# Self attention in a Trainium2 transformer kernel: scores two steps on issued ahead of a step's transposes, and their maxima ahead of the copy

## The chip, the cores and the metric

The kernel runs on one core of one Trainium2 chip. The metric is device time in microseconds (us) of one execution, and the time given for a kernel is the median of its runs. TensorE (PE) has 128 by 128 cells and writes to PSUM, which has eight banks; VectorE (DVE), ScalarE (ACT) and GpSimd (POOL) read PSUM and SBUF; SyncE (SP) issues the DMAs.

## The reference

The reference is a network of four layers on x of 4 batches, 256 rows and 256 features. Each layer has a cross attention and a feed-forward part, all with their own weights. The part that matters here is the self attention at the head of the feed-forward part of layer 2 (16 heads of 16 features, causal mask):

```python
q, k, v = (h @ wq + bq), (h @ wk + bk), (h @ wv + bv)   # h = rms norm of x
q, k = rope(q), rope(k)
p = softmax(q @ k.T / sqrt(16) + causal_mask)           # per batch and head
x = x + (p @ v) @ wo
```

After it come a router with 8 experts and the experts' products, which end the layer. The excerpt is a paraphrase: the kernel has to give the whole network's output in f32.

## The kernel before

One program with one instruction list for each engine; engines meet only in semaphores. The stage of the change is `pe_self`, `act_self` and `dve_self`, which stand in `pe_pre2`, `act_pre2` and `dve_pre2` behind the projections (`pe_qkv` and its partners) and ahead of the layer's experts (`ffn(2)`).

The work is cut into 32 steps, t = 0 to 31 (`sa_part`, L2093). A step has four of the 16 heads in it. Eight steps belong to a batch: four for the first 128 queries, with 128 keys (short steps, t mod 8 = 0 to 3), and then four for the last 128 queries, with 256 keys (long steps, t mod 8 = 4 to 7). So `SA_OF_Q` is 4, and four steps make one block of queries. A step goes through the engines like this:

- **S(t)**, scores, PE: `pe_scores` (L2222), two mask products (L2232) and six score products (L2242) into banks 0 and 1 (t even) or 4 and 5 (t odd). It waits for the exponentials of step t-2, which read the same banks.
- **M(t)**, maxima, DVE: `dve_maxima` (L2102), one reduction of both banks (L2106).
- **E(t)**, exponentials, ACT: four activations with the maxima as bias (L2337), from the score banks into `sa_p[t % 2]`.
- **T(t)**, transposes, PE: `turned` in `pe_self` (L2249), four (short) or eight (long) transposes (L2259) of `sa_p` into banks 2 and 3. There is one pair of these banks, so T(t) waits for the copy of step t-1 (semaphore `pt`) and for E(t) (semaphore `p`).
- **C(t)**, copy, DVE: `turned` in `dve_self` (L2348), banks 2 and 3 to SBUF (L2353).
- **V(t)**, values, PE: `values` (L2263), every second step, for the two steps t and t+1 (L2276).

Besides, for each block of queries: the reciprocals of the sums and their spreading on DVE (L2359, L2360, at t mod 4 = 3, ahead of C), their transposes on PE (`sums_transposed`, L2284, at t mod 4 = 0), their copy on ACT (`sums_evacuated`, L2329, after E of t mod 4 = 1), the normalising product on DVE (L2367, t mod 4 = 2), the output projection on PE (`project`, L2290, t mod 4 = 3) and the addition to x on DVE (`added`, L2373 to L2375, t mod 4 = 0 from t = 8). `dve_normed` (L1899) prepares a later block at t mod 4 = 1.

**W**, filler products: `pe_warm` (L303, L306) issues products whose result nobody reads, into bank 2. Since that bank holds transposes, W stands behind the wait for the copy of step t-1: three of them at t mod 4 = 2, and four at t = 1 and at t = 4.

The order on each engine is written out by hand in three loops over t (PE L2295, ACT L2331, DVE L2389). `SA_AHEAD` is 2: the scores of t+2 are issued in step t. Before the change the order of a step is, on PE, wait, W, T(t), S(t+2), V(t-2) and the block's own work; on DVE, reciprocals, C(t), M(t+2) and the block's own work.

Of the kernel before, what the change touches and what calls it, by code (L numbers as in the profile page):

```python
# [92 lines left out]
def build(nc, d, out):  # L93
    ctx = ExitStack()
    with ctx:
# [2150 lines left out]
        def pe_self():  # L2246
            pe, s = nc.tensor, pre[2]

            def turned(t):  # L2249
                b, q, j0, keys = sa_part(t)  # L2250
                if t:
                    pe.wait_ge(s.pt, t)
                    if t % SA_OF_Q == 2 or t in (1, 4):
                        pe_warm(3 if t % SA_OF_Q == 2 else 4, 2)
                pe.wait_ge(s.p, t + 1)
                for e in range(2):
                    for a in range(2):
                        for k in range(q + 1):
                            ins = pe.transpose(PS[:, 2 + e, (a * (q + 1) + k) * P:(a * (q + 1) + k + 1) * P],  # L2259
                                               sa_p[:, t % 2, e, a * keys + k * P:a * keys + (k + 1) * P], ident[:])  # L2260
                ins.then_inc(s.pt_ps, 1)

            def values(t):  # L2263

                b, q, j0, keys = sa_part(t)
                bq = t // SA_OF_Q
                pe.wait_ge(s.pt, t + 2)
                if j0 == 0:
                    pe.wait_ge(s.v, b + 1)
                    if bq >= 2:  # L2270
                        pe.wait_ge(s.x2, bq - 1)
                for a in range(2):
                    for k in range(q + 1):
                        for j in range(j0, j0 + 4):
                            out_ps = PS[32 * (j % 4):32 * (j % 4) + 32, 6 + q, (j // 4) * P:(j // 4 + 1) * P]
                            ins = pe.matmul(out_ps, sa_vm[b][:, k, j, a, :, :].rearrange("p e c -> p (e c)"),  # L2276
                                            turned_part(t + (j - j0) // 2)[:, j % 2, (a * (q + 1) + k) * P:(a * (q + 1) + k + 1) * P],
                                            start=(a == 0 and k == 0), stop=(a == 1 and k == q))
                ins.then_inc(s.pv, 2)

            def sums_transposed(bq):
                pe.wait_ge(s.one, bq + 1)
                for g in range(G):
                    ins = pe.transpose(PS[:, 6 + bq % QT, D + g * P:D + (g + 1) * P], sa_one[:, g * P:(g + 1) * P], ident[:])  # L2284
                ins.then_inc(s.oneT_ps, 1)

            def project(bq):
                pe.wait_ge(s.o, bq + 1)
                for g in range(G):
                    ins = pe.matmul(PS[:, 6 + bq % QT, 0:D], sa_oT[:, bq % QT, g, :], p2_wo[:, g, :], start=(g == 0), stop=(g == G - 1))  # L2290
                ins.then_inc(s.y_ps, 1)

            for t in range(1, SA_AHEAD):
                pe_scores(t)
            for t in range(SA_STEPS):  # L2295
                turned(t)
                if t + SA_AHEAD < SA_STEPS:
                    pe_scores(t + SA_AHEAD)
                if t and t % 2 == 0:
                    values(t - 2)  # L2300
                if t and t % SA_OF_Q == 0:
                    sums_transposed(t // SA_OF_Q - 1)
                if t >= SA_OF_Q and t % SA_OF_Q == 3:
                    project(t // SA_OF_Q - 1)
            values(SA_STEPS - 2)
            sums_transposed(B * QT - 1)
            pe_warm(6, 2)
            project(B * QT - 1)
# [15 lines left out]
        def act_self():  # L2324
            act, s = nc.scalar, pre[2]

            def sums_evacuated(bq):
                act.wait_ge(s.oneT_ps, bq + 1)
                act.activation(sa_oneT, PS[:, 6 + bq % QT, D:2 * D], ACT.Copy).then_inc(s.oneT, 1)  # L2329

            for t in range(SA_STEPS):  # L2331
                b, q, j0, keys = sa_part(t)
                act.wait_ge(s.mx, t + 1)
                for e in range(2):
                    for a in range(2):
                        h = 2 * (j0 + e) + a
                        ins = act.activation(sa_p[:, t % 2, e, a * keys:(a + 1) * keys],  # L2337
                                             PS[:, score_banks(t), a * keys:(a + 1) * keys][:, e, :], ACT.Exp,
                                             bias=p2_negmax[:, t % 2, e, a:a + 1], accum_out=small[:, q, 1, h:h + 1])
                ins.then_inc(s.p, 1)  # L2340
                if t > SA_OF_Q and t % SA_OF_Q == 1:
                    sums_evacuated(t // SA_OF_Q - 1)
            sums_evacuated(B * QT - 1)

        def dve_self(me):
            dve, s = nc.vector, pre[2]

            def turned(t):  # L2348
                cols = 2 * sa_part(t)[3]
                dve.wait_ge(s.pt_ps, t + 1)  # L2350
                if t >= 4:
                    dve.wait_ge(s.pv, t - 3)
                dve.tensor_copy(turned_part(t)[:, :, 0:cols], PS[:, 2:4, 0:cols]).then_inc(s.pt, 1)  # L2353

            def reciprocals(bq):
                dve.wait_ge(s.p, SA_OF_Q * (bq + 1))
                if bq:
                    dve.wait_ge(s.oneT_ps, bq)
                me.link(dve, dve.reciprocal(small[:, bq % QT, 2, :], small[:, bq % QT, 1, :]))  # L2359
                dve.tensor_copy(sa_one.rearrange("p (h c) -> p h c", h=H), over(small[:, bq % QT, 2, :], 2, HD)).then_inc(s.one, 1)  # L2360

            def normalised(bq):
                dve.wait_ge(s.oneT, bq + 1)
                dve.wait_ge(s.pv, SA_OF_Q * (bq + 1))
                if bq >= QT:
                    dve.wait_ge(s.y_ps, bq - 1)
                dve.tensor_tensor(sa_oT[:, bq % QT, :, :].rearrange("p g c -> p (g c)"), PS[:, 6 + bq % QT, 0:D], sa_oneT,  # L2367
                                  ALU.mult).then_inc(s.o, 1)

            def added(bq):  # L2370
                dve.wait_ge(s.y_ps, bq + 1)
                dve.wait_ge(ln.xn, 5 * NT + bq + 1)
                me.link(dve, dve.tensor_tensor(xn[:, bq, :], xn[:, bq, :], PS[:, 6 + bq % QT, 0:D], ALU.add))  # L2373
                dve.tensor_tensor(x[:, bq, :], x[:, bq, :], xn[:, bq, :], ALU.add).then_inc(s.x2, 1)
                ins = dve.scalar_tensor_tensor(p2_junk, xn[:, bq, :], 1.0, xn[:, bq, :], ALU.mult, ALU.mult,  # L2375
                                               accum_out=p2_ssq[:, bq:bq + 1])
                me.link(dve, ins)

            def mean_squares(part):
                at = slice(norm_part(part).start, norm_part(part).stop)  # L2380
                dve.tensor_scalar(rms_e[:, at], p2_ssq[:, at], 1.0 / D, RMS_EPS, ALU.mult, ALU.add).then_inc(s.ssq, 1)

            def tokens(tiles):
                for i in tiles:
                    dve.tensor_scalar(z[:, i, :], xn[:, i, :], rms_r[:, i:i + 1], None, ALU.mult).then_inc(s.z2, 1)

            for t in range(1, SA_AHEAD):
                dve_maxima(t)
            for t in range(SA_STEPS):  # L2389
                if t % SA_OF_Q == SA_OF_Q - 1:  # L2390
                    reciprocals(t // SA_OF_Q)
                turned(t)
                if t + SA_AHEAD < SA_STEPS:
                    dve_maxima(t + SA_AHEAD)
                if t % SA_OF_Q == 1:
                    dve_normed(5, t // SA_OF_Q)
                if t >= SA_OF_Q and t % SA_OF_Q == 2:
                    normalised(t // SA_OF_Q - 1)
                if t >= 2 * SA_OF_Q and t % SA_OF_Q == 0:
                    added(t // SA_OF_Q - 2)  # L2400
            mean_squares(0)
            added(B * QT - 2)
            dve.wait_ge(s.rr, 1)
            tokens(range(4))
            normalised(B * QT - 1)
            tokens(range(4, NT - QT))
            added(B * QT - 1)
            mean_squares(1)
            dve_parts(s.h, lambda k: p2_n2s[:, k:k + 1], s.low, (0, 1))
            dve.wait_ge(s.rr, 2)  # L2410
            tokens(norm_part(1))
            dve_parts(s.h, lambda k: p2_n2s[:, k:k + 1], s.low, (2, 3))
# [299 lines left out]
```

## Time and profile before

| | us |
|---|---|
| median of 3 runs | 1247.73 |
| lowest and highest | 1245.5 and 1248.54 |
| the profiled execution, its own time | 1244.87 |
| its span, first to last instruction | 1242.8 |

In the profiled execution the time around the span is 1244.87 - 1242.8 = 2.07 us. TensorE is busy for 1179.6 us of the span, VectorE for 917.5, ScalarE for 505.3 and GpSimd for 393.2. The self attention stands at 742 to 834 us. In the rows below, times are from the start of the span. A row of the timeline merges instructions of one line that follow each other; its second number runs from the start of the first to the end of the last. Products on PE are pipelined: the next one's start comes before the last one's end, so PE's pace is read from start to start.

### The profile page before, as it was taken

To read this page: it belongs to the slowest core of one execution; us is meant where nothing else is said; L and a number is where in the kernel's file an instruction comes from. 1 tells how busy PE (TensorE), PEld (TensorE's weight loads), DVE (VectorE), ACT (ScalarE), POOL (GpSimd) and SP (SyncE) were. 2 spreads that over 40 slices of the span, in tenths; PEclk is the share of its full clock that TensorE was granted. 3 is DMA by queue.
4 is the path that set the end of the run, shared out by engine and by line. 5 is a ranking of instruction groups with operands and counts; after the bars stand their busy time and mean duration, and the time that the engine had idled before them with its cause. 6 is when DMAs were issued, how large, how long until landed. Compare 5 with 4: busy or idle time off the path is not lost.

```text
span 1242.8 us, 21905 instructions
## 1 busy us (share of the span) xinstructions
PE 1179.6 (95%) x8530; PEld 768.3 (62%) x8559; DVE 917.5 (74%) x1718; ACT 505.3 (41%) x1141; POOL 393.2 (32%) x397
## 2 busy tenths in 40 slices
PE   6999999999999999999999989899999988999998
PEld 3664658999745555555766745564566665455556
DVE  3777976677677777778757798887866577777766
ACT  3523360111224333334453336653434353555553
POOL 1540215656305333334003330001534052433330
PEclk9999999999999999999999999999999999999999
DMA  4040141000065344443240000002532100533431
GB/s 150 2 161 22 49 148 39 1 1 2 5 218 161 119 119 119 116 117 105 94 150 1 3 15 1 2 1 60 168 128 92 61 19 1 151 113 113 123 119 56
DMA packets 41542, 97.18 MB, mean 78 GB/s; under 512 B 5446, under 2 KB 18246, under 8 KB 39392
## 3 DMA queue, kind: packets, MB, share of 16 engines
q1 hardware_dynamic: 41440, 95.79, 24.4%
q8 instruction: 68, 1.11, 0.4%
q14 instruction: 34, 0.28, 0.1%
HBM read 94.35 MB, written 1.42 MB: 77 GB/s over the span
## 4 chain that ended last, share of the span: by engine, by line
PE 76%; DVE 15%; issue 3%; ACT 3%; DMA 2%; POOL 1%; SPq 0%; DVEq 0%; ACTq 0%; POOLq 0%
PE PS L1461 9%; PE PS L1463 9%; PE PS L1462 9%; PE PS L1508 5%; PE PS L1510 5%; PE PS L1509 5%; PE PS L1074 3%; PE PS L1092 2%; PE PS L1271 2%; PE PS L306 2%; PE PS L1060 2%; PE PS L1062 2%; PE PS L1061 2%; PE PS L2259 1%; DVE small L577 1%
## 5 line engine op out<-in xcount | busy, mean ns | idle before, releaser
L1718 POOL TENSOR_TENSOR arena<-arena,m_g 128x512 f32<-128x512 f32 x142 | 196.7, 1406 | 351.6 <-DMA m_g<-gate_rows 344.1
L1461 PE MATMUL PS<-arena 128*128 128x512 f16 x608 | 230.7, 379 | 3.0 <-DVE arena L1656 2.4
L1462 PE MATMUL PS<-arena 128*128 128x512 f16 x608 | 230.7, 379 | 0.0
L1463 PE MATMUL PS<-arena 128*128 128x512 f16 x608 | 230.6, 379 | 0.0
L1508 PE MATMUL PS<-arena 128*128 128x256 f16 x608 | 166.3, 274 | 6.6 <-DVE arena L1671 5.0
L1510 PE MATMUL PS<-arena 128*128 128x256 f16 x608 | 166.3, 274 | 0.0
L1509 PE MATMUL PS<-arena 128*128 128x256 f16 x608 | 166.2, 273 | 0.0
L1611 ACT ACTIVATE arena<-PS 128x512 f32<-128x512 f32 x112 | 66.8, 597 | 226.6 <-PE PS L1463 219.9
L1659 DVE SCALAR_TENSOR_TENSOR arena<-arena,PS 128x512 f32<-128x512 f32 x112 | 76.8, 685 | 77.1 <-ACT arena L1611 75.9
L1671 DVE TENSOR_TENSOR arena<-arena 128x512 f16<-128x512 f32 x142 | 128.5, 909 | 2.2 <-ACT arena L1622 1.8
L1463 PEld LDWEIGHTS PS<-arena 128*128 128x128 f16 x608 | 59.5, 98 | 71.9 <-issue 0.3
L1461 PEld LDWEIGHTS PS<-arena 128*128 128x128 f16 x608 | 59.5, 98 | 63.8 <-DVE arena L1656 3.4
L1462 PEld LDWEIGHTS PS<-arena 128*128 128x128 f16 x608 | 59.5, 98 | 57.9 <-issue 0.2
L1145 POOL TENSOR_TENSOR arena<-arena 128x256 f32<-128x256 f32 x96 | 67.6, 726 | 79.4 <-DVE arena L1175 79.3
L1622 ACT ACTIVATE arena<-arena 128x512 f16<-128x512 f32 x142 | 87.0, 618 | 2.9 <-PE PS L1510 2.9
L1662 DVE TENSOR_TENSOR arena<-arena,PS 128x512 f32<-128x512 f32 x112 | 77.0, 687 | 12.6 <-DVE arena L1659 0.9
L1552 DVE SCALAR_TENSOR_TENSOR arena<-w_stage,arena 128x512 f16<-128x512 f32 x80 | 78.9, 988 | 6.3 <-ACT arena L1547 6.3
L1508 PEld LDWEIGHTS PS<-arena 128*128 128x128 f16 x608 | 59.5, 98 | 36.4 <-issue 8.8
L1509 PEld LDWEIGHTS PS<-arena 128*128 128x128 f16 x608 | 59.6, 98 | 16.9
L306 PE MATMUL PS<-causal_b,ident_b 128*128 128x512 bf16 x246 | 60.0, 379 | 7.2 <-DVE arena L2353 5.7
L1510 PEld LDWEIGHTS PS<-arena 128*128 128x128 f16 x608 | 59.6, 98 | 7.1
L2337 ACT ACTIVATE arena<-PS,arena 128x128 f32<-128x128 f32 (+1 forms) x128 | 52.0, 420 | 21.7 <-DVE arena L2106 21.5
(282 smaller groups left out, 2223.1 us busy)
## 6 DMA issues: line engine op xcount, KB each, us to landing
w_stage<-in_up SPq DMA_DIRECT2D x80, 256.0 KB, 3.0
m_g<-gate_rows SPq DMA_DIRECT2D x70, 256.0 KB, 4.1
arena<-in_heads SPq DMA_DIRECT2D x16, 1088.0 KB, 5.3
w_stage<-in_down SPq DMA_DIRECT2D x80, 128.0 KB, 2.1
m_g<-gate_rows SPq DMA_DIRECT2D x17, 512.0 KB, 4.0
m_g<-gate_rows SPq DMA_DIRECT2D x6, 448.0 KB, 3.9
m_g<-gate_rows SPq DMA_DIRECT2D x6, 384.0 KB, 4.1
m_g<-gate_rows SPq DMA_DIRECT2D x6, 320.0 KB, 4.1
```

What stands on the lines that cost most here:

```text
L306: nc.tensor.matmul(PS[:, free, :], ident_b[:], mask_lat, start=True, stop=True)
L1461: pe.matmul(to, w_hi, x_hi, start=(k == 0), stop=False)
L1462: pe.matmul(to, w_lo, x_hi, start=False, stop=False)
L1463: ins = pe.matmul(to, w_hi, x_lo, start=False, stop=(k == KT - 1))
L1508: pe.matmul(to, h_hi, w_hi, start=(c == 0 and i % 2 == 0), stop=False)
L1509: pe.matmul(to, h_hi, w_lo, start=False, stop=False)
L1510: ins = pe.matmul(to, h_lo, w_hi, start=False, stop=(last and i % 2 == 1))
L1552: nc.vector.scalar_tensor_tensor(up_w[:, c % 2, 1, :], up_in[:, c % 2, :], SPLIT, up_w[:, c % 2, 0, :], ALU.mult, ALU.subtract).then_inc(s ...
L1622: act.activation(hid_part(n, 0, st), m_b[:, st % PRODUCTS, :], ACT.Copy).then_inc(s.hi, 1)
L1662: dve.tensor_tensor(m_b[:, st % PRODUCTS, :], a, u_ps, ALU.mult).then_inc(s.prod, 1)
L1671: dve.tensor_tensor(hid_part(n, 1, st), m_b[:, st % PRODUCTS, :], hid_part(n, 0, st), ALU.subtract).then_inc(s.lo, 1)
L1718: pool.tensor_tensor(p, p, m_g[:, st // 2 % 2, st % 2, :], ALU.mult).then_inc(s.c, 1)
```

## The change

PE issues S(t+2) before T(t) in place of behind it, and DVE issues M(t+2) before the reciprocals and C(t). The filler products keep their place at the head of the step with their wait for the copy of t-1, now ahead of S(t+2). Since S(t+2) no longer stands behind T(t), nothing else keeps E(t+2) from writing over the half of `sa_p` that T(t) reads: ACT gets a wait for it.

```diff
 PE, turned(t)
                 if t:
                     pe.wait_ge(s.pt, t)
-                    if t % SA_OF_Q == 2 or t in (1, 4):
-                        pe_warm(3 if t % SA_OF_Q == 2 else 4, 2)
                 pe.wait_ge(s.p, t + 1)
 PE, the loop
             for t in range(SA_STEPS):
-                turned(t)
+                if t % SA_OF_Q == 2 or t in (1, 4):
+                    pe.wait_ge(s.pt, t)
+                    pe_warm(3 if t % SA_OF_Q == 2 else 4, 2)
                 if t + SA_AHEAD < SA_STEPS:
                     pe_scores(t + SA_AHEAD)
+                turned(t)
                 if t and t % 2 == 0:
                     values(t - 2)
 ACT, the loop
                 act.wait_ge(s.mx, t + 1)
+                if t >= 2:
+                    act.wait_ge(s.pt_ps, t - 1)
 DVE, the loop
             for t in range(SA_STEPS):
+                if t + SA_AHEAD < SA_STEPS:
+                    dve_maxima(t + SA_AHEAD)
                 if t % SA_OF_Q == SA_OF_Q - 1:
                     reciprocals(t // SA_OF_Q)
                 turned(t)
-                if t + SA_AHEAD < SA_STEPS:
-                    dve_maxima(t + SA_AHEAD)
```

## Rows read from the trace of the kernel before

**Rows 1.** The page: busy time, share of the span and instructions of each engine.
```profile
PE 1179.6 (95%) x8530; PEld 768.3 (62%) x8559; DVE 917.5 (74%) x1718; ACT 505.3 (41%) x1141; POOL 393.2 (32%) x397
```

**Rows 2.** The windows view, 742 to 834 us: length, engines' busy us, clock, DMA.
```profile
742.00:834.00 92.00, 83.50 (x917) 52.11 (x927) 79.22 (x135) 58.34 (x267) 0.98 (x1) 1.00 0.01 2
```

**Rows 3.** Waits, 742 to 834 us: who waited, us in total, times, longest.
```profile
ACT arena L2337 <- DVE arena L2106: 21.5, 20, 1.6
...
PE PS L306 <- DVE arena L2353: 5.7, 10, 1.1
```

**Rows 4.** The chain that ended last: start, us; E(12), and T(28) two batches on.
```profile
776.49 1.94 ACT arena L2337 x8
...
821.45 1.08 PE PS L2259 x8
```

**Rows 5.** Timeline of DVE: start, length; C9, reciprocals, C11, addition, C13, M15, C17, M19.
```profile
772.11 0.69 DVE L2353 COPY arena<-PS 128x512 f32<-128x512 f32 x1
...
776.70 0.24 DVE L2359 RECIPROCAL small<-small 128x16 f32<-128x16 f32 x1
...
777.18 0.68 DVE L2353 COPY arena<-PS 128x512 f32<-128x512 f32 x1
...
781.94 0.41 DVE L2373 TENSOR_TENSOR xn<-xn,PS 128x256 f32<-128x256 f32 x1
...
783.18 1.22 DVE L2353 COPY arena<-PS 128x1024 f32<-128x1024 f32 x1
784.32 1.21 DVE L2106 TENSOR_REDUCE arena<-PS 128x4 f32<-128x1024 f32 x1
...
793.55 0.69 DVE L2353 COPY arena<-PS 128x512 f32<-128x512 f32 x1
794.15 0.68 DVE L2106 TENSOR_REDUCE arena<-PS 128x4 f32<-128x512 f32 x1
```

**Rows 6.** Timeline of PE: projection, T12, S14 (two rows), V10, T13, T17, S19 (two rows).
```profile
777.26 1.03 PE L2290 MATMUL PS<-arena 128*128 128x256 f32 x4
778.56 1.06 PE L2259 MATMUL PS<-ident,arena 128*128 128x128 f32 x8 [0.27 <-ACT arena L2337]
779.56 0.82 PE L2242 MATMUL PS<-arena 32*128 32x512 f16 x6
780.31 0.39 PE L2232 MATMUL PS<-causal_b,ident_b 128*128 128x256 bf16 x2
780.63 0.64 PE L2276 MATMUL PS<-arena 128*32 128x128 f32 x16
...
781.48 1.04 PE L2259 MATMUL PS<-ident,arena 128*128 128x128 f32 x8
...
792.85 0.60 PE L2259 MATMUL PS<-ident,arena 128*128 128x128 f32 x4
793.29 0.38 PE L2232 MATMUL PS<-causal_b,ident_b 128*128 128x256 bf16 x2
793.61 0.50 PE L2242 MATMUL PS<-arena 32*128 32x256 f16 x6
```

**Rows 7.** Timeline, first steps: T0, C0, W of step 1, C1, T3, C5.
```profile
748.26 0.66 PE L2259 MATMUL PS<-ident,arena 128*128 128x128 f32 x4
...
748.98 0.68 DVE L2353 COPY arena<-PS 128x512 f32<-128x512 f32 x1
...
749.72 1.04 PE L306 MATMUL PS<-causal_b,ident_b 128*128 128x512 bf16 x4 [0.15 <-DVE arena L2353]
...
751.35 0.69 DVE L2353 COPY arena<-PS 128x512 f32<-128x512 f32 x1 [1.05 <-PE PS L2259]
...
754.94 0.66 PE L2259 MATMUL PS<-ident,arena 128*128 128x128 f32 x4
...
761.74 1.23 DVE L2353 COPY arena<-PS 128x1024 f32<-128x1024 f32 x1 [0.54 <-PE PS L2259]
```

**Rows 8.** Waits of PE in the whole span: us in total, times, longest.
```profile
PE PS L1508 <- DVE arena L1671: 5.0, 8, 2.6
```

## The prediction

> **What bounds the kernel now.** I read the page first: PE is busy for 95% of the span and no other engine for more than 74% [rows 1], so time is gained or lost where PE stands still. The windows view then gives the stage of the change, 742 to 834 us: 92 us long, PE busy for 83.5 of them and VectorE for 79.2, at full clock (granted 1.00, the 2.4 GHz level) [rows 2]. Two engines are nearly full there, and 8.5 us of standing PE is all that a new order could give. The waits say who waits for whom: ScalarE waits 21.5 us for the maxima, which costs nothing in itself, while PE's longest sum, 5.7 us in 10 times, is W waiting for the copy C [rows 3]. The chain shows the other place where PE stands: E(12) starts at 776.49 and T(12) at 778.56, so T follows the start of a long E after 2.07 us, 0.27 us of them idle on PE [rows 4, 6]. Eight steps take one period, and the periods repeat: T(12) stands at 778.56 and T(28), two batches on, at 821.45, so a period is 21.44 us [rows 4, 6].
>
> **Prices.** From start to next start, or to the start of the consumer:
> - S on PE: long, 779.56 to 780.70, 1.14 until M can start 0.04 later (1.07 until PE goes on); short, 793.29 to 794.11, 0.82 [rows 6].
> - M and C on VectorE: long 1.14 each until the next instruction (783.18 to 784.32), short 0.60 (793.55 to 794.15); the end of a C lies 1.22 or 0.69 after its start [rows 5]. PE answers 0.06 us later, as W at 749.72 does to C(0), which ends at 749.66 [rows 7].
> - Addition to x: 781.94 to 783.18, 1.24. Reciprocals and spreading: 776.70 to 777.18, 0.48 [rows 5].
> - W of four: 1.04 us from the first start to the last end, of which 0.38 is the length of one product (as long as the same-sized ones elsewhere), so 0.22 each and 0.88 for four [rows 7].
>
> **The change, as a walk through the queues.** No instruction is added but ScalarE's wait, and no DMA moves (SP and POOL aren't touched). What changes is who stands behind whom. E(t+2) can begin without T(t) having been issued ahead of S(t+2): that loop (E, T, S, M, E) loses T. But C(t-1), for which W, T(t) and the banks wait, now stands on VectorE behind M(t+1), and M(t+1) waits for S(t+1). Before, C(t-1) ran while PE did S(t+1). After, PE does S(t+1) and T(t-1), and then has nothing: behind T(t-1) comes W, which needs C(t-1), and S(t+2), whose inputs are there, is queued behind W. I follow this from one W-wait to the next, measured at the end of the copy that releases it: C1, C5, C9, C13 and so on.
>
> *Short to long (C9 to C13).* Before: C9 ends at 772.80, C13 at 784.40, 11.60 us [rows 5]. After: from C9's end to the start of S(14), PE does W, S12, T10, V8, S13, T11 and the projection. These are the instructions that now fill it from C9's end until the projection is over, 777.26 + 0.97 = 778.23 (0.97 is its length of 1.03 less an overlap of 0.06, about that of S), so 5.43 us [rows 5, 6]. S14 adds 1.14, then VectorE is full: 0.04, M14 1.14, C12 1.14, addition 1.24, M15 1.14 (S15 is ready by then: 0.07 before S14's end PE goes on, and T 1.00, V10 and sums 0.85, S15 1.14 put its end 2.9 us after S14's, while M15 begins 3.56 after it), C13 1.22. Sum 5.43 + 1.14 + 0.04 + 1.14 + 1.14 + 1.24 + 1.14 + 1.22 = 12.49. **Loss 0.89 us.**
>
> *Long to short (C13 to C17).* Before: 784.40 to 794.24, 9.84 us [rows 5]. PE is full from C13's end to the start of T17 at 792.85, 8.45 us [rows 6]. After, the same instructions stand there in another order, then S19 0.82, 0.04, M19 0.60, C17 0.69: 10.60. **Loss 0.76 us.** The path over VectorE ties with it: S18 ends at about 6.8 (8.45 less T16, V14 and the sums, which I estimate from rows 6 at 1.7), and 0.04, M18 0.60, C16 0.60 and the addition 1.24 make 9.28, while M19 is due at 9.31.
>
> *The first copies.* C0 stood at 748.98; after, S2 takes T0's place at 748.26, ends 0.82 later, then 0.04 and M2 0.60, so C0 starts at 749.72: loss 0.74 [rows 7]. W of four, S3 and M3 follow, 0.06 + 0.88 + 0.82 + 0.04 + 0.60 = 2.40 from C0's end to C1's start; C0's end is 750.41, so C1 starts at 752.81 in place of 751.35 [rows 7]: loss 1.46 so far.
>
> *C1 to C5.* Before: 752.04 to 762.97, 10.93 us [rows 7]. After: C1's end to T3's old place, 754.94, is 2.90 us of PE (W, S4, T2, V0); then S5 1.14, 0.04, M5 1.14, reciprocals 0.48, C3 0.69, 0.06, W of four 0.88, S6 1.14. Now T4, V2, the sums and S7: -0.07 + 1.00 + 0.85 + 1.14 = 2.92; then 0.04, M7 1.14, C5 1.22. Sum 13.79, **loss 2.86 us.** This is the one place where S, M, reciprocals, C and W stand strictly in a row.
>
> *Sum.* To C1 1.46; to C5 2.86; C5 to C9 as long-to-short 0.76 (the addition that is missing there is on the path that isn't taken); C9 to C29 three times 0.89 and twice 0.76, 4.19. Together 9.3. Behind C29 there are no more S and M; what is left (T, C, T, C, V) took a wait for E(31) before, which is gone since E(31) has long ended: between 0 and a gain of 0.3 (the idle of T12), I take 0.2. So **+9.1 us**. What comes after the stage is PE's dense work on the experts, which begins that much later; it has no clock of its own, so I let nothing be given back. The profiled execution stood at 1244.87 us and the median at 1247.73. The sum is a difference and goes on either: 1254.0 for the profile, **1256.8 us** for the median, 0.73% slower. ScalarE's new wait costs nothing: T(t) is issued just behind S(t+2), and M(t+2) takes as long as T(t); were that cover gone, E would start up to 1.00 later, and it has slack, since PE asks for E(14) only at S16.
>
> **A rule against the row.** PE's longest idle stretches, before W14, W22 and W30, grow to some 2.1 us (12.49 less 5.43 to S14's start and, behind it, 1.07 for S14, 1.00, 0.85, 1.07 and 1.00 for T12, V10 with the sums, S15 and T13). PE's longest wait for an operand of the experts is 2.6 us now, in another stage, and in the stage here the granted clock is 1.00 [rows 8, 2]. The sum therefore has no term for the clock. The Trainium skill, "TensorE: Matmul & The Clock Gate", section "Part 1: The HAM clock gate", says that an idle PE falls to 1.2 GHz; by that rule the time would be the 1265 to 1282 us of the third rival. These rows show no fall to set beside it.
>
> **The rivals.**
> 1. *Faster.* The place is the wait E to T and the wait C to W. If what held each W was in truth the loop over the exponentials, taking T out of it shortens a long pair of steps from 2.07 + 1.00 + 1.14 + 1.22 to the same without 1.00, and PE's idle time shrinks. For it: the 21.5 us that ScalarE waits for the maxima [rows 3]. Against it: at W, PE waits for C and not for E. It decides only from the point at which PE has work as long as a C between T(t-1) and W, and the steps ahead of W (t mod 4 = 1) have none: V comes at even t, the projection at t mod 4 = 3. Its gain is between 0 and 8.5 us [rows 2]; in the middle, 1243.5. The Trainium skill, "Perfetto Trace Analysis", section "Optimization Strategy", speaks for it: find the gaps of the engine that should be full and make what they wait for start sooner. Chance 0.07.
> 2. *No difference.* The stage gets longer only by the repeated losses of some halves, or PE's bound is loose enough that half the walk isn't seen: under 3.7 us, about 1249.5. For it: each loss per half period is under 1 us, and VectorE's and PE's paths tie in places. Against it: the first five steps lose 4.3 us in a row that has no slack. That the change in effect does nothing belongs here too. Chance 0.08.
> 3. *Clock.* The waits before W14, W22 and W30 make the granted clock fall to the 1.2 GHz level. The 8.45 us of full PE behind each would at most double: one fall 1265, three 1282. For it: the waits are twice as long as any in the stage now. Against it: rows 8. Chance 0.05.
>
> **How the numbers follow.** Forecast 0.80, rivals 0.07, 0.08, 0.05. A measurement of this kernel tells about 0.3% (3.7 us) from no change. So slower 0.85, same 0.08, faster 0.07. Own range of the forecast: the two halves are good to 0.2 us each (1.2 us in all), the first steps to 1 us, and the runs before spread over 3 us. That makes 1252 to 1261, and holds most of the 0.80.
>
> **What the profile would show.** Right: C13 follows M15 and M15 the addition without a gap; PE idle before W14 of 1.9 to 2.4 us, before W18 of about 1.0; T12 to T28 46.2 us instead of 42.9; C5 starting near 766.1 in place of 761.7; waits of W for C near 15 us in sum; clock 1.00 throughout; stage about 101 us. Wrong: ScalarE's waits for the maxima fall and PE's idle does not grow (rival 1), or a granted clock under 1 in the stage (rival 3).

## The result and the profile after

The changed kernel takes 1259.12 us (median of 6 runs, 1256.19 to 1262.34) against 1246.03 us (6 runs): a ratio of 1.0105, 95% interval 1.009 to 1.012, or 13.1 us slower. Forecast were 1256.8 us and 9.1 us of loss, from the 1247.73 us of the first three runs of before; three more runs bring that median to 1246.03.

The profiled execution of the changed kernel took 1262.34 us with a span of 1260.6; it is the slowest of the six, so its 17.8 us over the old span overstate the loss. The page, busy time and clock in 40 slices:

```profile
PE 1187.9 (94%) x8530; PEld 772.3 (61%) x8559; DVE 914.5 (73%) x1718; ACT 505.0 (40%) x1141; POOL 393.6 (31%) x397
...
PEclk9999999999999999999999999999999999899999
```

VectorE's and ScalarE's busy times are within 3 us of those of before [rows 1]; PE did no more instructions but shows 8 us more, since some ran at a lower clock. From S(1) to V(30) the stage took 99.28 us; the same stretch of the kernel before is shown below it (windows view: length, busy PE, weight loads, DVE, ACT, POOL, granted clock):

```profile
748.00:847.28 99.28, 83.13 (x859) 51.31 (x867) 73.03 (x120) 54.94 (x256) 0.00 (x0) 0.95 0.01 1
```

```profile
747.52:832.92 85.40, 77.98 (x858) 49.02 (x867) 73.14 (x120) 55.64 (x256) 0.00 (x0) 1.00 0.01 2
```

So 13.9 of the 17.8 us are in the stage, 0.5 ahead of it (748.00 against 747.52, in code that is the same) and 3.4 behind it. The waits in the stage, which answer to rows 3:

```profile
PE PS L306 <- DVE arena L2356: 15.7, 10, 2.4
ACT arena L2340 <- DVE arena L2106: 13.4, 13, 2.3
ACT arena L2340 <- PE PS L2257: 12.6, 6, 3.9
DVE arena L2106 <- PE PS L2242: 10.8, 14, 2.4
```

W's wait for the copy (L2356 is the old L2353) grew by 10.0 us, from 5.7 to 15.7, in the same ten places. ScalarE waits less for the maxima, as the change wants, and is none the better for it: E(t) now waits for T(t-2), the new wait (L2257 is the old L2259). That wait costs nothing, as forecast: in the changed kernel's stage neither PE nor VectorE waits for ScalarE at all. The queue on VectorE that releases W(14), timeline:

```profile
785.20 1.22 DVE L2106 TENSOR_REDUCE arena<-PS 128x4 f32<-128x1024 f32 x1
786.34 1.21 DVE L2356 COPY arena<-PS 128x1024 f32<-128x1024 f32 x1
787.47 0.41 DVE L2376 TENSOR_TENSOR xn<-xn,PS 128x256 f32<-128x256 f32 x1
...
788.72 1.22 DVE L2106 TENSOR_REDUCE arena<-PS 128x4 f32<-128x1024 f32 x1
789.86 1.21 DVE L2356 COPY arena<-PS 128x1024 f32<-128x1024 f32 x1
```

M14, C12, the addition, M15 and C13 follow each other without a gap, and C13 ends at 791.07. On PE, T(13) ends and nothing follows until it:

```profile
788.10 1.04 PE L2257 MATMUL PS<-ident,arena 128*128 128x128 f32 x8
791.36 0.59 PE L306 MATMUL PS<-causal_b,ident_b 128*128 128x512 bf16 x2 [2.22 <-DVE arena L2356]
...
811.34 1.04 PE L2257 MATMUL PS<-ident,arena 128*128 128x128 f32 x8
814.79 1.06 PE L306 MATMUL PS<-causal_b,ident_b 128*128 128x512 bf16 x2 [2.41 <-DVE arena L2356]
815.64 0.63 PE L2232 MATMUL PS<-causal_b,ident_b 128*128 128x256 bf16 x2
...
818.86 1.94 PE L2274 MATMUL PS<-arena 128*32 128x128 f32 x32
```

C13 ends 1.93 us after T(13) does; the idle time in the row is longer because the record of one of the three W is missing. The last rows are the same place one period later. There two W take 1.06 us in place of 0.59 and V(20) 1.94 in place of 1.08. The windows view says why (the clock is the third number from the end):

```profile
811.00:814.00 3.00, 1.38 (x12) 1.02 (x10) 2.93 (x6) 2.44 (x11) 0.00 (x0) 1.00 0.00 0
814.00:815.00 1.00, 0.21 (x1) 0.28 (x3) 0.65 (x2) 1.00 (x6) 0.00 (x0) 0.54 0.00 0
815.00:820.00 5.00, 5.00 (x42) 3.22 (x44) 1.73 (x2) 1.14 (x8) 0.00 (x0) 0.50 0.00 0
820.00:821.00 1.00, 1.00 (x18) 0.46 (x10) 0.52 (x2) 0.53 (x4) 0.00 (x0) 0.54 0.00 0
821.00:824.00 3.00, 3.00 (x28) 2.12 (x26) 2.28 (x4) 1.26 (x7) 0.00 (x0) 1.00 0.00 0
```

In the wait before W(22) the granted clock fell to 0.50, the 1.2 GHz level, at about 814.1, when PE had done nothing since 812.38, and it rose again some 7 us later. It is what the Trainium skill, "TensorE: Matmul & The Clock Gate", section "Part 1: The HAM clock gate", says of an idle PE, and the trace agrees for this place. Yet the three waits are of one length: from the end of T to the end of the copy it is 1.93 us before W(14), 1.95 before W(22) and 1.94 before W(30). (The 2.22 and 2.41 us of the rows differ because the missing W is twice as long at the lower clock.) The first brought no fall, the second one, and in the third case the clock fell at about 841.4, with PE at work again:

```profile
837.58 1.04 PE L2257 MATMUL PS<-ident,arena 128*128 128x128 f32 x8
840.85 0.59 PE L306 MATMUL PS<-causal_b,ident_b 128*128 128x512 bf16 x2 [2.23 <-DVE arena L2356]
841.28 1.80 PE L2257 MATMUL PS<-ident,arena 128*128 128x128 f32 x8
```

So such a wait makes a fall possible and not certain.

All kernels below are compared from one end of a copy to the next, read from VectorE's timeline, in us. "Stage" is S(1) to V(30), the clock its granted clock.

| kernel | C0-C1 | C1-C5 | C5-C9 | C9-C13 | C13-C17 | C17-C21 | C21-C25 | C25-C29 | stage | clock |
|---|---|---|---|---|---|---|---|---|---|---|
| before | 2.38 | 10.93 | 9.83 | 11.60 | 9.84 | 11.62 | 9.82 | 11.61 | 85.40 | 1.00 |
| changed | 3.07 | 13.84 | 10.89 | 12.37 | 10.88 | 12.38 | 13.85 | 12.38 | 99.28 | 0.95 |
| e1 | 3.06 | 12.55 | 10.99 | 13.08 | 10.99 | 13.09 | 10.99 | 13.07 | 96.33 | 1.00 |
| e2 | 3.52 | 22.71 | 15.87 | 19.14 | 15.86 | 21.34 | 15.87 | 19.43 | 144.07 | 0.79 |
| e3 | 3.20 | 11.82 | 10.07 | 11.99 | 10.08 | 12.00 | 10.08 | 12.00 | 89.61 | 1.00 |
| e4 | 3.07 | 13.85 | 11.16 | 12.80 | 10.88 | 12.80 | 10.87 | 12.79 | 96.61 | 1.00 |
| e5 | 2.45 | 11.71 | 10.05 | 11.34 | 10.04 | 11.33 | 10.05 | 11.34 | 86.07 | 1.00 |
| e6 | 3.07 | 13.85 | 10.88 | 12.39 | 10.87 | 12.38 | 10.88 | 12.37 | 95.07 | 1.00 |
| e7 | 2.44 | 10.40 | 9.70 | 11.67 | 9.70 | 11.67 | 9.71 | 11.68 | 84.74 | 1.00 |
| e8 | 2.39 | 10.39 | 9.47 | 11.39 | 9.47 | 11.41 | 9.47 | 11.39 | 84.30 | 0.98 |
| e9 | 2.39 | 10.38 | 9.65 | 11.39 | 9.48 | 11.39 | 9.47 | 11.39 | 83.32 | 1.00 |
| e10 | 3.37 | 12.19 | 9.47 | 10.69 | 9.49 | 10.68 | 9.48 | 10.69 | 83.84 | 0.96 |

The falls stand out in it: C21 to C25 of the changed kernel is 13.85 where its like is 10.88 (2.97 us), and the end, C29 to V(30), is 6.72 us where e6 has 5.48 (1.24 us).

### The profile page after: what moved, and what is told of

It is laid out like the page before. It is cut to its first block, busy times and chain, and to the rows that moved or that the text cites. A ratio compares the mean times of both kernels' runs of the same rounds, so it can differ in the third digit from the quotient of the medians.

```text
span 1260.6 us, 21951 instructions
## 1 busy us (share of the span) xinstructions
PE 1187.9 (94%) x8530; PEld 772.3 (61%) x8559; DVE 914.5 (73%) x1718; ACT 505.0 (40%) x1141; POOL 393.6 (31%) x397
## 4 chain that ended last, share of the span: by engine, by line
PE 76%; DVE 15%; issue 4%; ACT 2%; DMA 2%; POOL 1%; SPq 0%; DVEq 0%; ACTq 0%; POOLq 0%
PE PS L1461 9%; PE PS L1463 9%; PE PS L1462 9%; PE PS L1508 5%; PE PS L1510 5%; PE PS L1509 5%; PE PS L1074 3%; PE PS L1092 2%; PE PS L306 2%; PE PS L1271 2%; PE PS L1060 2%; PE PS L1062 2%; PE PS L1061 2%; PE PS L2242 1%; DVE small L577 1%
## 5 line engine op out<-in xcount | busy, mean ns | idle before, releaser
L306 PE MATMUL PS<-causal_b,ident_b 128*128 128x512 bf16 x246 | 60.9, 383 | 17.4 <-DVE arena L2356 15.7
```

Source lines behind the costliest of these rows:

```text
L306: nc.tensor.matmul(PS[:, free, :], ident_b[:], mask_lat, start=True, stop=True)
```

## The experiments

**e1: PE's new order, VectorE's old one.**

```diff
 VectorE, against the changed kernel
-                if t + SA_AHEAD < SA_STEPS:
-                    dve_maxima(t + SA_AHEAD)
                 if t % SA_OF_Q == SA_OF_Q - 1:
                     reciprocals(t // SA_OF_Q)
                 turned(t)
+                if t + SA_AHEAD < SA_STEPS:
+                    dve_maxima(t + SA_AHEAD)
```

> PE issues S(t+2) before T(t) as in the changed kernel, VectorE keeps its old order C(t), M(t+2). Theory of the queues (C is late for W because it stands behind what was put ahead of it): C(t-1) no longer stands behind M(t+1), but T(t-1) now stands behind S(t+1), so C is late by S in place of M. Walked with the same prices: C1 1.3 us later than before, C1 to C5 1.7 us longer, short to long 0.8, long to short 0.7; in all +7 us over before (1.006), and PE idle before W14 of about 2 us, so the clock may fall there as in the changed kernel and add 3 us for each fall. Rival (it is the place of M on VectorE alone that costs): +0 to +2 us, PE idle before W14 of about 1 us.

1257.44 us, ratio 1.0096 (1.0075 to 1.0117), or some 12 us where 7 were expected; the stage is 10.9 us longer, at clock 1.00. The rival is out, and the theory holds in kind: C is late behind S as it is behind M. Its size doesn't: C1 to C5 lost 1.6 us for 1.7, but the repeated halves lost 1.2 and 1.5 where 0.7 and 0.8 were expected. The changed kernel without its falls loses 9.7 (e6 below), so with PE's new order the new order on VectorE is rather a help. PE's waits in the stage show where: beside W's there is one for ScalarE that the changed kernel doesn't have.

```profile
PE PS L306 <- DVE arena L2356: 12.4, 9, 2.2
PE PS L306 <- ACT arena L2340: 1.5, 1, 1.5
PE PS L2242 <- ACT arena L2340: 1.5, 3, 0.5
```

**e2: VectorE's new order, PE's old one** (the VectorE part of the change's diff alone, on the kernel before).

> VectorE issues M(t+2) before C(t), PE keeps its old order W, T(t), S(t+2). Theory of the queues: C(t) now waits for M(t+2), which waits for S(t+2), which stands behind T(t): every step runs T, S, M, C in a row. Short to long 14.9 us in place of 11.6, in all +20 to +40 us over before, with falls of the clock on top. Rival (the two halves of the change are independent, each with about half of the loss): +3 to +6 us.

One run: 1304.88 us, some 59 over before, stage 58.7 us longer. PE's waits in the stage:

```profile
PE PS L306 <- DVE arena L2353: 22.1, 10, 2.9
PE PS L2259 <- DVE arena L2353: 19.8, 17, 1.5
```

C waits for M, M for S, S stands behind T, T waits for the last C: the steps run in a row. The direction was right and the rival is out; the size lies above the range expected, at a clock of 0.79, and this run can't say how much of it is the order and how much the clock. The two halves of the change are no two halves of the loss: PE's alone costs the stage 10.9 us, both together 9.7, and VectorE's alone 58.7.

**e3: W and its wait back behind S.**

```diff
 PE, against the changed kernel
             for t in range(SA_STEPS):
-                if t % SA_OF_Q == 2 or t in (1, 4):
-                    pe.wait_ge(s.pt, t)
-                    pe_warm(3 if t % SA_OF_Q == 2 else 4, 2)
                 if t + SA_AHEAD < SA_STEPS:
                     pe_scores(t + SA_AHEAD)
                 turned(t)          # with W behind its wait for pt, as before
```

> The changed kernel with the wait for the copy and W moved behind S(t+2), to where they stood: PE does S(t+2), waits for C(t-1), W, T(t). Theory of the queues: S fills part of PE's wait, but S(t+2) now comes to wait for E(t), which on ScalarE stands behind the copy of the sums at t mod 4 = 2; walked, C1 is 1.6 us later than before, C1 to C5 0.7 longer, short to long 0.9 longer, long to short nothing. In all +4 to +5 us (1.0035), clock 1.00 in the stage. Rival (the loss is only that S stands behind W): within 1 us of before.

1250.92 us, ratio 1.0048 (1.0029 to 1.0067); stage +4.2 us, clock 1.00 in it. The rival's 1 us is out, and the sum is near the walk's, but in part by luck: C1 came 1.6 us later as walked and C1 to C5 took 0.9 more for 0.7, while short to long took 0.4 more for 0.9 and long to short 0.2 more for nothing. S fills part of the wait, and then a new one shows, S for the exponentials:

```profile
PE PS L306 <- DVE arena L2355: 5.8, 5, 2.2
PE PS L2232 <- ACT arena L2339: 2.0, 4, 1.0
PE PS L2242 <- ACT arena L2339: 1.9, 3, 0.6
```

**e4 and e6: filler in the wait**, so that PE is busy ahead of W.

```diff
 PE, against the changed kernel
             for t in range(SA_STEPS):
+                if t % SA_OF_Q == 2 or t == 4:
+                    pe.wait_ge(s.p, t + 1)
+                    pe_warm({2: 3, 4: 4, 6: 7}[t % 8], score_banks(t).start)   # e6: {2: 1, 4: 4, 6: 5}
                 if t % SA_OF_Q == 2 or t in (1, 4):
```

> The changed kernel with more filler products ahead of the wait for the copy (3 at t mod 8 = 2, 4 at t = 4, 7 at t mod 8 = 6), written to the score banks of t+2 once E(t) has read them, in time in which PE stands idle. The theory that what the forecast lacked (13.1 measured against 9.1) is the clock: granted clock 1.00 in the whole stage, stage times as walked, +9 to +10 us over before (1.0075), that is 3 to 4 us less than the changed kernel. Rival (the walk itself is 4 us short, the clock costs nothing): no faster than the changed kernel, 1.0105 or more.

> e4 again with fewer filler products, so that they end before the copy does (1 at t mod 8 = 2, 4 at t = 4, 5 at t mod 8 = 6). Theory (falls of the clock are what the changed kernel loses in the stage beyond the walk): the stage, S1 to V30, takes 95 us (85.4 before, 99.3 changed), clock 1.00 in it; in all +10 to +11 us over before. Rival (walk short, clock free): stage 99 us.

e4: 1258.41 us, ratio 1.0101 (1.0082 to 1.012). The clock is 1.00 in the stage, but the 3 to 4 us under the changed kernel did not come: its filler ended after the copy and cost 0.4 us in each short-to-long half. e6 mends that: all its copies come at the changed kernel's pace, and no half shows a fall (S(1) to V(30)):

```profile
745.97:841.04 95.07, 87.51 (x894) 50.85 (x894) 73.02 (x120) 55.05 (x256) 0.00 (x0) 1.00 0.01 2
```

95.07 us against 99.28: the 4.2 us between them are the two falls of 2.97 and 1.24. The clean order costs 95.07 - 85.40 = 9.7 us. In whole time e6 is 1256.4 us, ratio 1.0095 (1.0074 to 1.0116): 2.7 us under the changed kernel by the medians and 1.2 by the ratios, with intervals that overlap. So this stands on the two traces, which differ by the falls and nothing else in the pace of the copies. That the filler is what kept the clock up is not shown: e1, with waits of up to 2.2 us and no such filler, has no fall in its stage either.

**e5: the new order only where no W follows.** Steps 0 to 3 and all t mod 4 = 1 keep the old order.

```diff
 PE, against the changed kernel (VectorE alike: M first only if not old)
+                old = t < SA_OF_Q or t % SA_OF_Q == 1
...
+                if old:
+                    turned(t)
                 if t + SA_AHEAD < SA_STEPS:
                     pe_scores(t + SA_AHEAD)
-                turned(t)
+                if not old:
+                    turned(t)
```

> The changed kernel with the old order of both engines kept in the steps t = 0 to 3 and in every step t mod 4 = 1, the step ahead of a wait for the copy with W; all other steps in the new order. Theory of the queues: only where a wait follows does it matter that C stands behind M and T behind S. C1 as before, C1 to C5 0.7 us longer than before, short to long 0.2 to 0.4 shorter, long to short as before: in all within 1 us of before, granted clock 1.00 in the stage. Rival (the new order costs wherever it stands, in three steps of four here): +4 us or more.

1247.5 against 1245.14 us, ratio 1.0016 (1.0004 to 1.0028), so some 2 us in whole time where under 1 was expected; stage 86.07 us, +0.7, at clock 1.00; short to long 0.27 us shorter than before, C1 to C5 0.8 longer, long to short 0.2 longer. 21 of the 32 steps in the new order cost the stage next to nothing, and the rival's 4 us are out: the loss is in the steps ahead of W and in the first four.

**e7 and e8: no W at all**, in the old order and in the new one. Both leave out only the 32 filler products of the stage; the sums of the network are whole.

> The kernel before, without the 32 filler products W of the stage. If the clock holds, the 0.65 us of each W leaves the path: short to long 11.0 in place of 11.6, long to short 9.0 in place of 9.8 (VectorE becomes the bound), 7 us faster in all (0.9945). If the clock falls where PE idles without W, each fall gives back 1.5 to 3 us: with four or more falls the kernel is no faster than before.

> The changed kernel without W and its wait ahead of S. Theory of the queues: no wait for the copy stands ahead of S(t+2) any more; like e3 with 0.65 us less for each W: 2 us under before if the clock holds, slower than before if it falls three times or more. Rival (C behind M costs by itself, with W or without): +6 us or more at a clock of 1.00 in the stage.

e7: ratio 1.0017 (1.0001 to 1.0033). My expectation of 7 us was wrong, and not for the clock, which held in the profiled run: the stage is only 0.7 us shorter. Taking W out uncovered the loop over the exponentials, T waiting for E, in the kernel before and in e7:

```profile
PE PS L2259 <- ACT arena L2337: 1.3, 4, 0.5
```

```profile
PE PS L2257 <- ACT arena L2335: 8.4, 13, 1.2
```

So that loop is real, and W had stood in front of it. The clock counts in the other runs: the mean clock of e7's twelve is 0.995 by the median, that of before's 29 beside them 0.999. At 1.000 e7 takes 1242.79 to 1243.92 us (three runs), at 0.990 1254.99. So W does hold the clock up. e8, where T is out of the loop, has the stage at 84.30 us (one fall in it) and 1242.77 us by the median against 1245.14; the ratio is 0.9998 (0.998 to 1.0017), since its runs spread from 1239.86 to 1252.67. The four stages make a square: old order 85.40 with W and 84.74 without; new order 95.07 (e6) with and 84.30 without. W costs 0.7 us in the old order and 10.8 in the new one (near 12, if e8's fall is taken out: its end, C29 to V(30), is 6.02 us where e9's is 4.88).

**e9: filler that waits for what S waits for.** e8 with

```diff
+                if t % 8 == 6:
+                    pe.wait_ge(s.p, t + 1)
+                    pe_warm(3, score_banks(t).start)
                 if t + SA_AHEAD < SA_STEPS:
                     pe_scores(t + SA_AHEAD)
```

> e8 (new order, no W behind the wait for the copy) with three filler products at t mod 8 = 6, 12 in all in place of 32, ahead of S(t+2) and into its own banks, in the 2 us in which PE waits there. Theory of the queues: what cost in the changed kernel is that W's wait for C stands ahead of S; here the filler waits for E(t) only, as S does. Stage S1 to V30 82.7 us with a granted clock of 1.00 (85.4 before, 84.3 in e8 with one fall), in all 2 to 3.5 us under before (0.998), and fewer slow runs than e8 had. Rival (any filler ahead of S costs what it did in the changed kernel): 87 us or more.

Stage 83.32 us at clock 1.00, so these 12 filler products ahead of S cost next to nothing where they don't wait for the copy; what 32 would cost there no run shows. In whole time 1244.42 against 1245.12, ratio 0.9998 (0.9983 to 1.0013): the 2 to 3.5 us expected can't be seen, and runs with a low mean clock (0.991, 1248.94 us) are still among the twelve.

**e10: ScalarE's copy of the sums one step later.**

```diff
 ScalarE, against e9
-                if t > SA_OF_Q and t % SA_OF_Q == 1:
+                if t > SA_OF_Q and t % SA_OF_Q == 2:
                     sums_evacuated(t // SA_OF_Q - 1)
```

> e9 with ScalarE's copy of the sums moved from behind E(t) at t mod 4 = 1 to behind E(t) at t mod 4 = 2, so that E(10), E(14) and so on don't stand behind a copy that waits for PE. Theory: PE's wait of 0.64 us ahead of S(t+2) at t mod 8 = 2 goes, 0.6 us less in each short-to-long half: stage 80.5 us, 4 to 6 us under before (0.996). Rival (VectorE is the bound of the stage without W): stage as in e9, 82.7 us.

1241.38 us against 1245.12, ratio 0.9973 (0.996 to 0.9987), the one version whose interval lies below the kernel before, by 0.3% where 0.4% was expected. Short to long went from 11.39 to 10.69, the 0.7 us of PE's wait before S(12), S(20) and S(28); in e9 that row is

```profile
771.93 0.82 PE L2242 MATMUL PS<-arena 32*128 32x512 f16 x6 [0.64 <-ACT arena L2340]
```

and in e10 S(12) follows without a wait:

```profile
773.46 0.66 PE L2257 MATMUL PS<-ident,arena 128*128 128x128 f32 x4
774.04 0.82 PE L2242 MATMUL PS<-arena 32*128 32x512 f16 x6
```

Its stage of 83.84 us holds a fall in the first steps (C0 to C5 takes 2.8 us more than in e9), without which it would be near 81.0, against 80.5 expected. That fall came in a wait of 0.98 us, which e9 has too, without a fall. Whether the kernel before, in the old order, would gain as much from ScalarE's later copy was not run. Moving the copy is what the Trainium skill, "Perfetto Trace Analysis", section "Optimization Strategy", asks for, to make what a gap waits for start sooner, and here the trace agrees: the gap of 0.64 us went.

## Why the prediction was right or wrong

- **The mechanism: right.** C(t-1) behind M(t+1), with S queued behind W: W's waits grew from 5.7 to 15.7 us where about 15 were named. e5 shows the place, e3 that S behind W is a part of it, and e7 with e8 that the order costs only together with W.
- **The walk: right to 0.6 us.** To C1 1.45 (0.76 at C0 and 0.69 behind it) for 1.46; C1 to C5 2.91 for 2.86; short to long 0.77 for 0.89; long to short 1.04 to 1.06 for 0.76; the end -0.15 for -0.2 (e6). Sum in the stage 9.7 for 9.1. The long-to-short half was mis-sized: from C13's end to S(19) PE's work took 8.67 us in the new order (791.07 to 799.74) and not the 8.45 of the old one, and M began 0.11 after S and not 0.04. PE's idle time before W(14) was 2.22 as shown, about 2.0 with a W whose record is missing, for 1.9 to 2.4. T12 to T28 took 49.5 us for 46.2, of which 2.97 are the fall.
- **The step that failed: "The sum therefore has no term for the clock".** It rested on a misreading. I set PE's longest wait of another stage, 2.6 us [rows 8], against the clock of the stage of the change, 1.00, where the clock behind that very wait was the one to read. The trace of before has a fall right behind it (timeline, then windows):

```profile
1076.93 0.38 PE L1463 MATMUL PS<-arena 128*128 128x512 f16 x1
1079.88 0.27 PE L1508 MATMUL PS<-arena 128*128 128x256 f16 x1 [2.57 <-DVE arena L1671]
```

```profile
1077.00:1080.00 3.00, 0.43 (x4) 0.14 (x3) 3.00 (x3) 0.97 (x2) 3.00 (x3) 1.00 0.39 137
1080.00:1081.00 1.00, 1.00 (x7) 0.70 (x6) 1.00 (x2) 0.63 (x2) 1.00 (x2) 0.52 0.57 139
1081.00:1083.00 2.00, 2.00 (x9) 1.20 (x8) 2.00 (x2) 0.52 (x1) 1.54 (x1) 0.50 0.97 278
```

  So "these rows show no fall to set beside it" holds for the rows and not for the trace they were taken from: PE's longest wait was followed by a fall, while one of 2.37 us, some 20 us ahead of it, was not. In the changed kernel the waits of 2 us came, and two of three brought one. Rival 3 (chance 0.05) so holds beside the forecast and not in its place, but at a price far below mine: I doubled the 8.45 us of PE work behind a fall, and the falls gave 2.97 and 1.24 us. The first lasted some 7 us and the second 3.4, and ScalarE and VectorE hide part of either. That the time still lies within 1252 to 1261 owes something to luck: a loss of 13.1 us is four over the sum, and the range was that wide for other reasons.
- **Rival 1** (faster) was out for this kernel, but the loop that it names is there; with W gone it is what counts (e7's 8.4 us), and e10 is faster with one wait of that loop taken away. **Rival 2** is out: the interval of the ratio begins at 1.009.
- **"I let nothing be given back"**: nothing was. But the profiled run lost 3.4 us behind the stage, about 1.5 of them at a fall at 1015 to 1019 us, in the cross attention of layer 3, and 1.7 at one at 1073 to 1077, in the experts of layer 3; the profiled run of before has no fall at these places. The other five runs of the changed kernel have mean clocks of 0.995 and 0.996, the profiled one 0.992, and before's runs beside e5 to e8 0.999 by the median. In those runs of before 0.996 and 0.997 go with 1246.3 us on average and 1.000 with 1243.7, and beside e9 and e10 0.997 with 1247.1 and 1.000 with 1242.7. By these figures I estimate that clocks of 0.995 to 0.996 in place of 0.999 cost 3 to 5 us, and the medians leave 13.1 - 9.7 = 3.4 to explain. So the size fits, but where the falls of the unprofiled runs were, and whether a longer stage brings more of them later on, stays open.

## What to carry to other kernels

When an instruction is moved ahead in two queues, look for the third party that waits at the head of one of them: here a filler that keeps the clock up waited for the copy, and everything moved ahead was moved in behind it. Let such a filler wait for no more than what follows it needs. An order that loses with one companion may lose nothing without it (e8, e9), and win with the next wait taken away as well (e10), so try the pair before the order is dropped. Before a wait is called the bound, ask what stands next behind it, as W hid the exponentials here. And where a long wait is taken as harmless, read the granted clock just behind that very wait.

## What the runs showed of the hardware that was not expected

One fall of the clock shows 0.50 from about 814.1 to 820.9 us and ends while PE is fully busy; another begins at 841.4, after PE had started again. The first cost 2.97 us, though PE's work was about twice as slow from W(22) to its end, and the second 1.24 us, near the end of the stage. Equal waits gave no fall and a fall: 1.93 and 1.95 us at the same place of the program, one period apart, and one of 2.37 us at the same place of the kernel before, where the clock stayed at 1.00, and of the changed one, where it fell to 0.50 at about 1073.5, after PE had worked for 1.1 us (before, then changed):

```profile
1056.63 0.39 PE L1461 MATMUL PS<-arena 128*128 128x512 f16 x1 [2.37 <-DVE arena L1656]
```

```profile
1072.35 0.39 PE L1461 MATMUL PS<-arena 128*128 128x512 f16 x1 [2.37 <-DVE arena L1656]
```

In e10 the clock fell in a wait of 0.98 us. So runs of one kernel differ: e8's from 1239.86 us (clock 1.000) to 1252.67 (0.990).
